# A flag made earlier, and two engines that branch on it ahead of their last steps

### Which function is being tuned?

```python
h = jnp.concatenate([x, latents], axis=1)
attn = jnp.where(full_mask[:, None, None, :], attn, -jnp.inf)      # layer 0, mask of integers
attn = jax.nn.softmax(attn.astype(jnp.float32), axis=-1)
out = rmsnorm(attn_out @ out_w + out_b + residual, postnorm_w)
out = jax.nn.gelu(out @ mlp_w1 + mlp_b1) @ mlp_w2 + mlp_b2 + residual
...
scores = jnp.einsum('bkgld,bksd->bkgls', q, k) * scale             # layer 1
scores = scores + encoder_attention_mask[:, :, None, :, :]
attn = jax.nn.softmax(scores, axis=-1)
x = out @ Wo + bo + hidden_state
return (x - mu) * jax.lax.rsqrt(var + EPS) * gamma + beta
```

### Which lines change?

The letter of the `flag` step moves from next to last in the string to 31 places before the end, ahead of the last products. `ORDER` is cut behind that step into `BODY` and `ENDING`. SyncE and VectorE walk through `BODY`, wait for the flag's store, load it and branch; the steps of `ENDING` stand in both arms, ahead of the general path in one of them. SyncE's `ENDING` is the two stores of the output and the wait for them; VectorE's is the remaining `den` and `spread` steps, `stats` and `norm`. TensorE, ScalarE and GpSimd branch at their end as before. VectorE's steps move, otherwise unchanged, into a function `steps(dve, some)`.

```diff
-    "FEEGFEFFFEEGFEEFGEFFGEFFFFGGGJG")
+    "JFEEGFEFFFEEGFEEFGEFFGEFFFFGGGG")
...
+BODY_END = ORDER.index(("flag",)) + 1
+BODY, ENDING = ORDER[:BODY_END], ORDER[BODY_END:]
...
-def where_flagged(eng, flag_stored, flag_dram, general):
+def where_flagged(eng, flag_stored, flag_dram, general, ending=None):
 
     eng.wait_ge(flag_stored, 16)
     value = eng.value_load(flag_dram[0:1, 0:1], min_val=0, max_val=P)
     with eng.If(value > 0):
+        if ending:
+            ending(eng)
         general(eng)
     with eng.Else():
-        eng.nop()
+        if ending:
+            ending(eng)
+        else:
+            eng.nop()
...
-                for step in ORDER:
+                for step in BODY:
...
-                    if kind == "norm":
-                        blk = a[0]
+                def ending(sp):
+                    for blk in range(QB):
                         sp.wait_ge(y_step[blk], 2)
                         sp.dma_start(out[0, blk * P:(blk + 1) * P, :], y[:, blk]).then_inc(y_stored, 16)
-                sp.wait_ge(y_stored, 16 * QB)
-                where_flagged(sp, flag_stored, flag_dram, general.sync)
+                    sp.wait_ge(y_stored, 16 * QB)
+
+                where_flagged(sp, flag_stored, flag_dram, general.sync, ending)
...
-                where_flagged(dve, flag_stored, flag_dram, general.vector)
+                steps(dve, BODY)
+                where_flagged(dve, flag_stored, flag_dram, general.vector, lambda dve: steps(dve, ENDING))
```

More of the change, by code:

```diff
@@ L177 @@
     "EGCFECFECFCEDFECGCDFECECECECFGECFGECFECECECGFECFECFDECEFCDEFEGECFECEFECFEGECFCGECGDEFECEFEGCDFEEJFCEFEECFCFFECGEDGFDEEFF"
-    "FEEGFEFFFEEGFEEFGEFFGEFFFFGGGJG")
+    "JFEEGFEFFFEEGFEEFGEFFGEFFFFGGGG")
 PRODUCTS = [("product", n, kb) for n, job in enumerate(JOBS) for kb in range(job.layer.NKB)]
 ORDER = order()
+BODY_END = ORDER.index(("flag",)) + 1
+BODY, ENDING = ORDER[:BODY_END], ORDER[BODY_END:]
+assert ("turn", NJOBS - 1) in BODY
 def among(kinds):
@@ L2241, in _ @@
                 dve.memset(keys0_w[ONES_ROW:P], TWO_ONES).then_inc(keys0_ones, 1)
[L2243 to L2334, removed]
-                    if kind == "row":
-                        h = a[0]
-                        dve.wait_ge(projected, L0.NG * (h + 1))
-                        if h == 0:
-                            dve.wait_ge(x_biased, 2 * HALVES)
-                        else:
-                            dve.wait_ge(squared, h)
-                            dve.wait_ge(norm_step, 3 * h)
-                        dve.tensor_tensor(row[:], sum0_ps.rearrange("p (o q) -> p o q", q=P), x_o0[:, :, h * P:(h + 1) * P],
-                                          ALU.add).then_inc(row_done, 1)
-                    if kind == "invert":
-                        h = a[0]
-                        dve.wait_ge(rms_done, h + 1)
-                        dve.reciprocal(rms[:], rms[:]).then_inc(norm_step, 1)
-                        dve.wait_ge(norm_step, 3 * h + 1)
-                        for o in range(HALVES):
-                            dve.scalar_tensor_tensor(out=normed[:, o], in0=row[:, o], scalar=column["norm"][:, o:o + 1], in1=rms[:],
-                                                     op0=ALU.mult, op1=ALU.mult).then_inc(norm_step, 1)
-                    if kind == "up":
-                        k = 2 * a[0] + a[1]
-                        if k == 0:
-                            dve.wait_ge(mask_seen, QB)
-                        if k >= 2:
-                            dve.wait_ge(hidden_done, k - 1)
-                        dve.tensor_tensor(up[:, k % 2].rearrange("p (f q) -> p f q", q=P), bank(step).rearrange("p (f q) -> p f q", q=P),
-                                          column["b1"][:, 4 * a[1]:4 * a[1] + 4].unsqueeze(2).to_broadcast([P, 4, P]), ALU.add).then_inc(up_done, 1)
-                    if kind == "cube":
-                        k = 2 * a[0] + a[1]
-                        dve.wait_ge(up_squared, k + 1)
-                        dve.tensor_scalar(cubic[:, k % 2], cubic[:, k % 2], GELU_B, 1.0, ALU.mult, ALU.add).then_inc(inner, 1)
-                        dve.wait_ge(inner, 2 * k + 1)
-                        dve.tensor_tensor(cubic[:, k % 2], cubic[:, k % 2], up[:, k % 2], ALU.mult).then_inc(inner, 1)
-                    if kind == "tanh":
-                        k = 2 * a[0] + a[1]
-                        dve.wait_ge(tanh_done, k + 1)
-                        if a[0]:
-                            dve.wait_ge(x1_done, HALVES * a[0])
-                        dve.scalar_tensor_tensor(out=hidden[:, 512 * a[1]:512 * a[1] + 512], in0=cubic[:, k % 2], scalar=1.0, in1=up[:, k % 2],
-                                                 op0=ALU.add, op1=ALU.mult).then_inc(hidden_done, 1)
-                    if kind == "down":
-                        c, o = slice(a[0] * P, (a[0] + 1) * P), a[1]
-                        dve.scalar_tensor_tensor(out=x1[:, o, c], in0=bank(step)[:, 0:P], scalar=0.5, in1=x_b2[:, o, c], op0=ALU.mult, op1=ALU.add).then_inc(x1_done, 1)
-                    if kind == "q1":
-                        h = a[0]
-                        c = slice(h * P, (h + 1) * P)
-                        dve.wait_ge(q1_read, HALVES * (h + 1))
-                        if h:
-                            dve.wait_ge(q1_step, 4 * h)
-                        for o in range(HALVES):
-                            dve.scalar_tensor_tensor(out=q_rest[:, o], in0=bank(step)[:, o * P:(o + 1) * P], scalar=column["q1"][:, o:o + 1],
-                                                     in1=pc_q1[:, o, 0, c], op0=ALU.add, op1=ALU.subtract).then_inc(q1_step, 1)
-                        dve.wait_ge(q1_step, 4 * h + 2)
-                        dve.tensor_copy(pc_q1[:, :, 1, c], q_rest[:]).then_inc(q1_step, 1)
-                        dve.wait_ge(q1_step, 4 * h + 3)
-                        dve.tensor_tensor(pc_q1[:, :, 2, c], q_rest[:], pc_q1[:, :, 1, c], ALU.subtract).then_inc(q1_step, 1)
-                    if kind == "stats":
-                        dve.wait_ge(projected, NJOBS)
-                        for blk in range(QB):
-                            dve.bn_stats(stats[:, blk], sum1_ps[:, blk * H:(blk + 1) * H]).then_inc(stat_step, 1)
-                        for blk in range(QB):
-                            dve.wait_ge(stat_step, QB)
-                            dve.bn_aggr(mean_var[:, blk], stats[:, blk]).then_inc(stat_step, 1)
-                        dve.wait_ge(stat_step, 2 * QB)
-                        dve.tensor_scalar(std[:].unsqueeze(2), mean_var[:, :, 1:2], EPS, None, ALU.add).then_inc(stat_step, 1)
-                        for blk in range(QB):
-                            dve.scalar_tensor_tensor(out=y[:, blk], in0=sum1_ps[:, blk * H:(blk + 1) * H], scalar=mean_var[:, blk, 0:1], in1=gamma,
-                                                     op0=ALU.subtract, op1=ALU.mult).then_inc(y_step[blk], 1)
-                        dve.wait_ge(root, 1)
-                        dve.reciprocal(std[:], std[:]).then_inc(scale_step, 1)
-                    if kind == "norm":
-                        blk = a[0]
-                        dve.wait_ge(scale_step, 1)
-                        dve.wait_ge(y_step[blk], 1)
-                        dve.scalar_tensor_tensor(out=y[:, blk], in0=y[:, blk], scalar=std[:, blk:blk + 1], in1=beta,
-                                                 op0=ALU.mult, op1=ALU.add).then_inc(y_step[blk], 1)
@@ L2413, in _, with steps @@
-                where_flagged(dve, flag_stored, flag_dram, general.vector)
+                def steps(dve, some):
+                    for step in some:
+                        kind, a = step[0], step[1:]
+                        if step in IN_BANK and kind in ("v0", "v1", "scan", "den", "spread", "up", "down"):
+                            dve.wait_ge(ring_full, IN_BANK[step] + 1)
+                        if kind in SPLITS:
+                            i, n = SPLIT_NO[step], split_columns(step)
+                            o = a[0] if kind != "k1" else 0
+                            left = rest[:, i % 2, 0:n]
+                            dve.wait_ge(split_read, i + 1)
+                            if i >= 2:
+                                dve.wait_ge(split_step, 3 * (i - 1))
+                            dve.scalar_tensor_tensor(out=left, in0=bank(step)[:, 0:n], scalar=column[kind][:, o:o + 1], in1=piece(step, 0),
+                                                     op0=ALU.add, op1=ALU.subtract).then_inc(split_step, 1)
+                            dve.wait_ge(split_step, 3 * i + 1)
+                            dve.tensor_copy(piece(step, 1), left).then_inc(split_step, 1)
+                            dve.wait_ge(split_step, 3 * i + 2)
+                            dve.tensor_tensor(piece(step, 2), left, piece(step, 1), ALU.subtract).then_inc(split_step, 1)
+                            if step == ("q0", 0):
+                                dve.wait_ge(in_masks, 32)
```

(144 more changed lines are left out.)

### Where does the old version spend its time?

One profiled execution on the slowest core, in us unless ns is written; L12 is line 12 of the kernel. 1 busy time (PEld: TensorE's weight loads), 2 busy tenths in 40 slices (PEclk: granted clock), 3 DMA queues, 4 the chain that ended last, 5 costly groups with the idle time before them and its releaser, 6 DMA issues.

```text
span 319.1 us, 7907 instructions; the slowest of 8 cores (309.1 to 319.1 us)
## 1 busy us (share of the span) xinstructions
PE 270.6 (85%) x3056; PEld 158.3 (50%) x3056; DVE 219.6 (69%) x497; ACT 167.6 (53%) x345; POOL 25.7 (8%) x34
## 2 busy tenths in 40 slices
PE   5895896987979639798969999999999899999960
PEld 1563654766878525475633444554443323445640
DVE  5474985437844326889896799999999866776041
ACT  1121044355664204338346587777786666978950
POOL 8104910000021000000100000000000000000000
PEclk9597587599969955569995899999999677999995
DMA  6999132329229840020020000000000000000001
GB/s 141 267 176 182 28 111 80 119 90 234 56 52 154 105 52 0 0 36 2 4 47 4 2 2 1 4 0 4 3 4 0 3 0 2 2 2 2 3 2 43
DMA packets 12372, 16.14 MB, mean 51 GB/s; under 512 B 4663, under 2 KB 11080, under 8 KB 12232
## 3 DMA queue, kind: packets, MB, share of 16 engines
q10 hardware_dynamic: 5440, 8.60, 13.5%
q1 hardware_dynamic: 6888, 6.96, 10.3%
HBM read 10.25 MB, written 1.49 MB: 37 GB/s over the span
## 4 chain that ended last, share of the span: by engine, by line
PE 60%; DVE 13%; DMA 8%; issue 7%; ACT 5%; ACTq 3%; POOL 1%; SPq 0%; DVEq 0%; POOLq 0%
PE s_psum L2047 18%; PE s_psum L1992 11%; DVE s_m_parts L2290 9%; PE s_psum L2022 8%; DMA s_queries<-s_m_turned 6%; PE s_psum L2014 4%; ACT s_probs L2199 3%; PE s_psum L2085 3%; PE s_psum L2104 3%; PE s_psum L2114 3%; DMA s_hT<-in_ctxT 3%; PE s_psum L1964 2%; PE s_psum L2064 2%; PE s_psum L2057 2%; PE s_psum L1937 1%
## 5 line engine op out<-in xcount | busy, mean ns | idle before, releaser
L2290 DVE TENSOR_REDUCE s_m_parts<-s_psum 128x1 f32<-128x512 f32 (+4 forms) x282 | 157.1, 612 | 31.9 <-PE s_psum L1992 30.6
L2199 ACT ACTIVATE s_probs<-s_psum 128x512 f32<-128x512 f32 (+2 forms) x266 | 136.5, 584 | 69.7 <-PE s_psum L2014 34.8
L2047 PE MATMUL s_psum<-s_probs,s_values 128*32 128x128 f32 (+3 forms) x1736 | 85.1, 321 | 2.5 <-ACT s_probs L2199 2.5
L1992 PE MATMUL s_psum<-s_keys,s_queries 48*128 48x512 bf16 (+2 forms) x320 | 64.5, 377 | 10.1 <-ACT s_probs L2199 2.7
L2047 PEld LDWEIGHTS s_psum<-s_probs,s_values 128*32 128x32 f32 (+1 forms) x1736 | 45.2, 116 | 31.8 <-issue 21.1
L2022 PE MATMUL s_psum<-s_queries,s_keys 50*128 50x256 bf16 (+3 forms) x338 | 41.9, 311 | 5.8 <-DVE s_m_parts L2290 3.2
L1992 PEld LDWEIGHTS s_psum<-s_keys,s_queries 48*128 48x128 bf16 (+1 forms) x320 | 18.7, 102 | 32.2 <-ACT s_probs L2199 10.2
L2022 PEld LDWEIGHTS s_psum<-s_queries,s_keys 50*128 50x128 bf16 (+1 forms) x338 | 12.9, 95 | 29.9 <-DVE s_m_parts L2290 11.9
L2014 PE MATMUL s_psum<-s_queries,s_keys 99*128 99x128 bf16 (+1 forms) x192 | 19.2, 246 | 5.7 <-DMA s_queries<-s_m_turned 5.7
L2187 ACT CAST s_m_turned<-s_psum 8x128 bf16<-8x128 f32 (+1 forms) x21 | 5.3, 252 | 29.0 <-PE s_psum L2000 28.9
L2014 PEld LDWEIGHTS s_psum<-s_queries,s_keys 99*128 99x128 bf16 (+1 forms) x192 | 15.2, 115 | 10.4 <-DMA s_queries<-s_m_turned 6.5
(11 more groups left out here) (105 smaller groups left out, 205.9 us busy)
## 6 DMA issues: line engine op xcount, KB each, us to landing
s_keys<-s_kp ACTq DMA_DIRECT2D x2, 1203.0 KB, 17.5
s_mask<-in_mask ACTq DMA_DIRECT2D x2, 800.5 KB, 7.0
s_w_1q<-in_w_1q ACTq DMA_DIRECT2D x2, 640.0 KB, 4.9
s_hT<-in_ctxT SPq DMA_DIRECT2D x1, 1152.0 KB, 14.1
s_keys<-s_pc_k ACTq DMA_DIRECT2D x6, 176.2 KB, 7.5
s_keys<-s_pc_k SPq DMA_DIRECT2D x6, 176.2 KB, 8.6
s_w<-in_w ACTq DMA_DIRECT2D x2, 512.0 KB, 5.9
s_kp<-s_pc_k SPq DMA_DIRECT2D x2, 300.8 KB, 8.9
```

Source lines behind the costliest of these rows:

```text
L1992: last = mm(ps[:, i * w:(i + 1) * w], q, k, start=True, stop=True)
L2047: last = mm(out_ps[32 * j:32 * j + 32, 0:job.NQ], v, probs[0:r, (FIRST_UNIT[n] + unit) % NPROB, c:c + job.NQ], start=start, stop=stop)
L2199: nc.scalar.activation(probs[0:r, unit % NPROB, 0:c], bank(step)[0:r, 0:c], ACT.Exp, scale=SCALE[job.layer]).then_inc(probs_ready, 1)
L2290: dve.tensor_reduce(largest, bank(step)[:, 0:len(heads) * w].rearrange("p (j k) -> p j k", k=w), AX.X, ALU.max)\
```

### How fast was the old version?

| what | value |
|---|---|
| time, median of 3 runs (lowest to highest) | 323.14 us (321.97 to 323.53) |
| span of the profiled execution, slowest core (5) | 319.1 us |
| spans of the 8 cores | 309.1 to 319.1 us |
| busy: TensorE, VectorE, ScalarE, GpSimd | 85%, 69%, 53%, 8% of the span |
| chain that ended last, by engine | TensorE 60%, VectorE 13%, DMA 8%, issue 7%, ScalarE 5% |

### Faster or slower?

| what | before | after |
|---|---|---|
| time, median of 13 runs (lowest to highest) | 321.97 us (318.56 to 323.53) | 325.6 us (322.84 to 329.21) |
| span of the profiled execution, slowest core | 319.1 us (core 5) | 321.1 us (core 1) |
| busy: TensorE, VectorE, ScalarE, GpSimd | 85%, 69%, 53%, 8% | 85%, 68%, 52%, 8% |
| chain that ended last: TensorE, VectorE, DMA, issue, ScalarE | 60, 13, 8, 7, 5% | 65, 12, 7, 7, 5% |

A forecast was written before the change was run, and what follows sets the result against it. Bounds: the tail behind the output's stores, and the stretch from about 294 us where TensorE runs nearly without a gap. 3.5 us off the tail and 1.5 us on for TensorE's wait gave about 2 us faster, 321.1 us (range 317.8 to 323.9).

The forecast's parts named there:

- The tail would lose 3 to 4 us: Behind the output's stores: 5.4 us without arithmetic would lose SyncE's flag load and branch, saving 3 to 4 us.
- The stores were taken to be home at 313.7 us: At the kernel's end: both output stores done at about 313.7 us, leaving 5.4 us to the span's end at 319.1.
- the sum: Over the whole kernel: 3.5 us off at the end, 1.5 us on for TensorE's wait, about 2 us faster.
- VectorE's own load and branch were not what ended last: At the kernel's end: VectorE's load and branch were shorter than the 5.4 us behind the output's stores.
- VectorE would be free again 3.3 to 5.3 us after the flag was made: Among the last products: flag made at about 296.2, VectorE free between 299.5 and 301.5, needed at about 299.9.
- the first step: At VectorE's early branch: load and branch take at most 4 us, so TensorE waits 0 to 2 us, likely 1.5.
- That wait would come through to the end whole, 1.5 us on: From the output projection on: TensorE sets the end, so its likely 1.5 us wait adds 1.5 us to the time.
- the second step: From TensorE's wait to the end: the wait, likely 1.5 us, adds just its own length.
- The strongest way to slower: At VectorE's early branch: far arm's code late, TensorE waits 4 to 5 us, 325 us; slower by over 0.5%: 0.16.

### Why was the prediction wrong?

The main cause of the measured outcome: VectorE stood still for 6.0 to 6.8 us at the early branch, ahead of a multiplication that TensorE needed, so TensorE idled for 3.0 to 3.9 us; and TensorE came back from that at half its clock on six of eight cores, which cost another 2.3 to 2.8 us. On these six cores the stretch from the start of the fourth last output projection to the start of the last one grew by 5.6 to 6.1 us, more than the 4.3 to 4.8 us that the tail behind it gained (2.3 us on the slowest core). With VectorE's branch put one step later, behind that multiplication, and nothing else changed, the kernel took 318.25 us, 1.1% less than the kernel before, where the change took 1.5% more.

- *The tail would lose 3 to 4 us, because SyncE's load and branch leave it.* Right in kind, and a little small. From the start of the last output projection to a core's end it was 10.5 to 10.8 us and became 6.0 to 6.4 us on seven of eight cores; on the slowest core it became 8.2 us, since its output stores were waited for 3.3 us instead of about 1.5 us. The stores were taken to be home at 313.7 us, but their issue ended at 313.41 and SyncE then waited 1.5 us for them, which adds up to 314.9, and SyncE's load of the flag starts at 315.0 in the trace: 4.1 us lay behind them, not 5.4 us. About 0.4 to 0.5 us of these were left on each core after the change, so load and branch were worth 3.4 to 3.8 us. The rest of the gain is that the stores came home some 0.5 to 1.2 us sooner behind the last projection on the seven cores, for which the sum had no term; no run isolates why.
- *VectorE's own load and branch were not what ended last.* Right: in the kernel before VectorE reached the instruction behind its branch at 315.3 and SyncE at 318.8. It fits that with SyncE alone branching early the tail fell to 7.4 to 7.7 us.
- *VectorE would be free again 3.3 to 5.3 us after the flag was made, and TensorE would wait 0 to 2 us, likely 1.5 us.* Here the first step failed. Load and branch were bounded by 4 us, and at the end of the kernel before they did take 3.8 us on SyncE (315.0 to 318.8) and 3.9 us on VectorE (311.4 to 315.3), both on the slowest core. In the middle of the work VectorE's load took 1.4 us and the branch up to the next instruction 3.3 to 4.2 us, so 4.7 to 5.6 us for both; VectorE was idle for 6.0 to 6.8 us, and the wait of TensorE was 3.0 to 3.9 us. The branch was that long because it jumps over the whole general path: with the arms swapped, so that the taken one came next, VectorE's idle time was 2.7 to 2.8 us and the time 318.37 us. Whether the length of that path or the jump as such is what costs, no run separates. Why the jump took longer here than at the end (2.9 to 3.3 us on the eight cores) stays open.
- *That wait would come through to the end whole, 1.5 us on.* Here the second step failed, and by the trace it decided the sign. Where the clock stayed, the wait came through as 3.3 us, and with the gain of the tail these two cores were 1.1 to 1.3 us faster in stretch and tail together; where it fell from 1.00 to 0.50, the stretch grew by 2.3 to 2.8 us more. The sum had no term for it. With five matmuls put into the wait the clock stayed at 1.00 through the stretch on all cores, and the time was 322.79 us where the change beside it took 326.12 us and the kernel before 322.98 us.
- *The strongest way to slower was a far arm whose code comes late, 325 us.* That names the first half of the mechanism, and it comes close to the time (325.6 us), but not by its parts, so the closeness is in part luck: it had a wait of 4 to 5 us and a tail that keeps most of its length; the wait was 3.0 to 3.9 us, the clock added the rest, and the tail did shrink.

The Trainium skill, page "Runtime: NRT & Kernel Launch", section "Instruction fetch mechanics", says that fetching ahead goes straight on, and that a taken branch to code outside what is held makes the engine wait for a fetch. The traces agree: 3.25 us between the branch and the first instruction of the far arm, with 1 or 2 packets more on the DMA queue that the profile lists as "instruction" than when the taken arm came next, where the branch cost about 0.1 us.

Left open: from slowest core to slowest core the profile accounts for 3.2 us of slowdown, the lower edge of the measured 3.2 to 6.6 us, and some 2 us of that are late output stores; the five other cores whose clock fell lost 1.1 to 1.4 us. So the size of the slowdown is only in part explained. Why the output stores came home some 2 us late on one core of eight, and on two of eight in a second execution of the change, isn't settled. Waits of 2.7 to 3.5 us for them were also seen on one or two cores with the branch last and with the arms swapped, and not in the kernel before (at most 2.1 us); no run isolates it. Nor is it shown why two cores kept their clock through a wait as long as that of others.

### What carries over to other kernels?

A branch is priced by where it goes and by what stands behind it. Here it paid to put the arm that is taken right after it, or to put the branch where its engine would be idle anyway. Count the wait for the flag, the load and the jump together. Check the slack step by step: the same 4.7 us of load and branch cost nothing one step later. And a wait of the engine that sets the time can have two prices, its length and the clock afterwards; here the second one was the difference between gain and loss.

### What did the runs show of the hardware?

A branch over a long path took VectorE 3.25 us on core 1 and up to 4.16 us on core 4, while the branch itself took 0.07 us; to the arm next in line it cost about 0.1 us (idle time 2.71 to 2.79 us with it, 2.62 to 2.70 us without). At the end of the kernel before, VectorE's way from its branch over the same path to its next instruction was 2.9 us on core 5 (312.4 to 315.3), and up to 3.3 us on another core. An idle time of TensorE of 3.0 to 3.9 us was followed by the lower clock on six of eight cores in one execution, and one of 3.0 to 3.5 us on eight of eight in another; on the other two cores of the first no fall followed, though their idle times were as long (3.05 and 3.07 us). And with SyncE alone branching early, the register load that stands behind the norm in VectorE's queue began before the norm had ended (315.69 against 316.45 us).
